# Gate projections two at a time in four tiles of a chunk, and a later place for the product with delta and for the gate

## The edit

The jobs z of slots 12, 14, 0 and 2 of a chunk become two jobs, those of tiles g + 1 and g + 2, and slots 13, 15, 1 and 3 have none. ScalarE follows: two SiLUs behind one another in the four slots, none in the other four, from three buffers in place of two; in slot 0 the SiLUs move from before `exp(4)` to before `exp(5)`, in slot 12 to behind `exp(7)`. On VectorE the product with delta of the tile before goes from behind scan pair 1 to behind scan pair 2, and the gate from between the two scans of pair 2 to between those of pair 3. On TensorE the last state sums and `skip` of the tile before, and the first three sums of the tile, move to slightly later shares of the slot. The order in which SyncE issues its loads is as it was.

```diff
--- before.py
+++ after.py
@@ -36,6 +36,15 @@
 
 def live(c):
     return 0 <= c < NCH
+
+
+def gates_of(c, m):
+    g = c * KE + m
+    if 3 < m < 12:
+        own = (g + 1,)
+    else:
+        own = (g + 1, g + 2) if m % 2 == 0 else ()
+    return [t for t in own if 0 <= t < TILES]
 
 
 def jobs_of(c, m):
@@ -62,8 +71,7 @@
         jobs += [("conv", c + 1, e), ("conv", c + 1, e + 1)]
     if behind and m == 4:
         jobs += [("out", c - 1, 3, 1)]
-    if 0 <= c * KE + m + 1 < TILES:
-        jobs += [("z", c * KE + m + 1)]
+    jobs += [("z", t) for t in gates_of(c, m)]
     if behind and m == 0:
         jobs += [("out", c - 1, 0, 0)]
     if live(c + 1) and m == 13:
@@ -190,7 +198,7 @@
     s_h = [s_hall[:, i] for i in range(4)]
     s_hb = [sb(f"s_hb{i}", [128, 2, TC], F32R) for i in range(3)]
     s_state = sb("s_state", [128, 256], F32)
-    s_sz = [sb(f"s_sz{i}", [128, TC], F32) for i in range(2)]
+    s_sz = [sb(f"s_sz{i}", [128, TC], F32) for i in range(3)]
     s_xm = sb("s_xm", [128, NT, D], F32)
     s_mix = sb("s_mix", [128, 2, KD, TC + 2], BF16)
     s_kk = sb("s_kk", [128, KD, TC], BF16)
@@ -908,32 +916,34 @@
                 if 0 <= g * NP + 2 + k < TILES * NP:
                     exponents(g * NP + 2 + k)
 
+            next_e(0)
+            upto(0.03)
             if 1 <= g <= TILES:
                 state_sum(g - 1, 6)
-            next_e(0)
             upto(0.05)
+            next_e(1)
+            upto(0.12)
             if 1 <= g <= TILES:
                 state_sum(g - 1, 7)
-            upto(0.1)
-            next_e(1)
-            upto(0.17)
+            upto(0.18)
+            next_e(2)
+            upto(0.26)
             if 1 <= g <= TILES:
                 skip(g - 1)
-            upto(0.18)
-            next_e(2)
             upto(0.28)
             next_e(3)
-            upto(0.3)
+            upto(0.34)
             given += held
             if live(c):
                 state_sum(g, 0)
-            upto(0.32)
+            upto(0.36)
             if live(c):
                 state_sum(g, 1)
-            upto(0.4)
+            upto(0.42)
+            next_e(4)
+            upto(0.44)
             if live(c):
                 state_sum(g, 2)
-            next_e(4)
             upto(0.56)
             if live(c):
                 state_sum(g, 3)
@@ -1047,9 +1057,9 @@
 
         def z_silu(g):
             w.wait_ge(*full("z", g))
-            if g >= 2:
-                w.wait_ge(v_gate, g - 1)
-            act.activation(s_sz[g % 2][:], bank("z", g)[:], AF.Silu
+            if g >= 3:
+                w.wait_ge(v_gate, g - 2)
+            act.activation(s_sz[g % 3][:], bank("z", g)[:], AF.Silu
                            ).then_inc(read_sem("z", g), 1)
 
         def x_dbl(c):
@@ -1150,8 +1160,8 @@
                 if ahead:
                     u_silu(c + 1, 2 * m - 8)
                     u_silu(c + 1, 2 * m - 7)
-                if 0 <= g + 1 < TILES:
-                    z_silu(g + 1)
+                for t in gates_of(c, m):
+                    z_silu(t)
 
             if post and m in (7, 8):
                 mix_then("xk", 0, c - 1, 4 * m - 26)
@@ -1191,8 +1201,6 @@
                 r_exp(c - 1, m - 12, 0)
                 r_ln(c - 1, m - 12, 0)
                 r_sigmoid(c - 1, m - 12, 0)
-            if m == 0:
-                silus()
             if post and m in (6, 7):
                 mix_then("xk", 0, c - 1, 4 * m - 24)
                 mix_then("xk", 0, c - 1, 4 * m - 23)
@@ -1208,6 +1216,8 @@
                 norm1(c - 1, 0)
             if kept and m == 1:
                 write_back(c - 1, 0, 0)
+            if m == 0:
+                silus()
             exp(5)
             if post and m == 5:
                 mix_prev(c - 1)
@@ -1230,13 +1240,13 @@
             if live(c - 2) and m == 0:
                 norm2(c - 2, 0)
                 norm2(c - 2, 1)
-            if 6 <= m <= 12:
+            if 6 <= m <= 11:
                 silus()
             exp(7)
             if live(c - 2) and m == 0:
                 norm2(c - 2, 2)
                 norm2(c - 2, 3)
-            if 1 <= m <= 5:
+            if 1 <= m <= 5 or m == 12:
                 silus()
 
         for c, m in SLOTS:
@@ -1339,7 +1349,7 @@
             w.wait_ge(pe_skip, g + 1)
             w.wait_ge(*readout("z", g))
             u = s_u[g // KE % 2][:, g % KE, :]
-            dve.tensor_tensor(out=u, in0=p_Y[:], in1=s_sz[g % 2][:], op=OP.mult
+            dve.tensor_tensor(out=u, in0=p_Y[:], in1=s_sz[g % 3][:], op=OP.mult
                               ).then_inc(v_gate, 1)
 
         def part(c, q, h):
@@ -1429,24 +1439,26 @@
                 mean_var(0, c - 1)
             if early:
                 mixes(c, m, 0, 0)
-            if 1 <= g <= TILES:
-                times_delta(g - 1)
             if on:
                 scans(g, 2, (0,))
             if early:
                 mixes(c, m, 0, 1)
+            if on:
+                scans(g, 2, (1,))
+            if 1 <= g <= TILES:
+                times_delta(g - 1)
+            if on:
+                scans(g, 3, (0,))
             if 1 <= g <= TILES:
                 gate(g - 1)
             if on:
-                scans(g, 2, (1,))
+                scans(g, 3, (1,))
             if not early:
                 mixes(c, m, 0, 0)
             if live(oc) and oq:
                 stats(0, oc, oq, 0)
             if rc == LAST:
                 add_x1(rc, rq, 1)
-            if on:
-                scans(g, 3)
             if not early:
                 mixes(c, m, 0, 1)
             if live(rc):
```

## What the kernel has to compute

```python
u, z = split(x @ in_proj_w.T)                 # 2048 channels each
u = silu(conv4(u))
dt_in, B = split(u @ x_proj_w.T)              # 1 and 16 columns
delta = softplus(dt_in * dt_w + dt_b)
h = exp(A * delta) * h + delta * B            # per step, 2048 x 16 states
y = sum_n(h * B) + u * D_param
y = y * silu(z)                               # the gate
x = layernorm(x + y @ out_w.T + out_b)
r = sigmoid((mu_r * x + (1 - mu_r) * x_prev) @ W_r.T)
k = relu((mu_k * x + (1 - mu_k) * x_prev) @ W_k.T) ** 2
x = layernorm(x + r * (k @ W_v.T))
```

## The kernel as it stood

| what | before |
|---|---|
| time, median (lowest to highest) of 3 | 3242.99 us (3239.28 to 3340.49) |
| the profiled execution's own time | 3249.79 us |
| its span, slowest core (all cores) | 3248.2 us (3220.5 to 3248.2) |
| VectorE busy | 2868.4 us, 88% of the span |
| GpSimd busy | 2695.0 us, 83% |
| TensorE busy | 2589.4 us, 80% |
| ScalarE busy | 2423.7 us, 75% |
| VectorE busy from 1200 to 1600 us | 93% (16.50 to 20.00 in each 20 us) |
| scans, one | 1258 ns, 2048 of them, 2454.8 us |
| multiply by B on GpSimd, one | 2365 ns, 1024 of them, 2396.8 us |
| chain that ended last | VectorE 23%, TensorE 23%, issue 19%, GpSimd 14%, ScalarE 11%, DMA 7% |
| two gates in a row, starts | 1394.39 and 1417.41 us |

### Profiler output for the unedited kernel

One profiled execution on the slowest core, in us unless ns is written; L12 is line 12 of the kernel. 1 busy time (PEld: TensorE's weight loads), 2 busy tenths in 40 slices (PEclk: granted clock), 3 DMA queues, 4 the chain that ended last, 5 costly groups with the idle time before them and its releaser, 6 DMA issues.

```text
span 3248.2 us, 51371 instructions; the slowest of 8 cores (3220.5 to 3248.2 us)
## 1 busy us (share of the span) xinstructions
PE 2589.4 (80%) x12640; PEld 1269.3 (39%) x12640; DVE 2868.4 (88%) x2956; ACT 2423.7 (75%) x3828; POOL 2695.0 (83%) x1220
## 2 busy tenths in 40 slices
PE   6457767878887888878888888888888888867786
PEld 2112223433443344433443334433444334432365
DVE  5567888899989999899999999999999999988874
ACT  3546765688877887688877888788877888766745
POOL 1678998889888998899989898989889898988850
PEclk9667877999999999999999999999999999977898
DMA  7778766755485555755566555755466555663450
GB/s 152 183 168 166 185 143 181 201 156 167 142 214 177 176 149 162 201 176 161 157 197 185 169 160 161 218 168 173 142 214 176 172 157 163 199 181 114 127 184 27
DMA packets 417841, 544.39 MB, mean 168 GB/s; under 512 B 45937, under 2 KB 334606, under 8 KB 412626
## 3 DMA queue, kind: packets, MB, share of 16 engines
q1 hardware_dynamic: 404690, 513.76, 53.3%
q0 software_dynamic: 12864, 27.34, 6.1%
HBM read 406.31 MB, written 176.69 MB: 179 GB/s over the span
## 4 chain that ended last, share of the span: by engine, by line
DVE 23%; PE 23%; issue 19%; POOL 14%; ACT 11%; DMA 7%; SPq 2%; DVEq 1%; ACTq 0%; POOLq 0%
DVE s_hall L1327 20%; PE p_d L651 14%; POOL s_hb L1526 10%; PE p_Y L651 5%; ACT s_dec L971 4%; POOL s_sp L1517 4%; PE p_e L651 3%; DMA dl_rows<-s_sp 2%; ACT L971 2%; DMA s_wb<-wout_bf 1%; DVE s_mix L1398 1%; DMA s_wx<-wx_bf 1%; SPq L432 1%; DVE s_stat L1375 1%; ACT L1052 1%
## 5 line engine op out<-in xcount | busy, mean ns | idle before, releaser
L1526 POOL TENSOR_TENSOR s_hb<-s_hall,s_brep 128x1024 fp32r<-128x1024 f32 x1024 | 2396.8, 2365 | 318.2 <-DVE s_hall L1327 255.6
L1327 DVE TENSOR_TENSOR_SCAN s_hall<-s_dec,s_state,p_B 128x512 f32<-128x512 f32 x2048 | 2454.8, 1258 | 125.1 <-ACT s_dec L971 62.0
L971 ACT ACTIVATE s_dec<-p_e 128x1024 f32<-128x1024 f32 x1024 | 1045.7, 1021 | 522.3 <-PE p_e L651 496.8
L651 PE MATMUL p_Y<-s_hb,s_sel 128*128 128x512 f32 x2048 | 823.1, 491 | 220.5 <-POOL s_hb L1526 217.5
L651 PE MATMUL p_e<-s_x,s_wx 64*128 64x512 bf16 x2048 | 425.4, 407 | 280.3 <-ACT s_dec L971 210.5
L651 PEld LDWEIGHTS p_Y<-s_hb,s_sel 128*128 128x128 f32 x2048 | 368.4, 209 | 428.4 <-issue 398.0
L651 PEld LDWEIGHTS p_e<-s_x,s_wx 64*128 64x128 bf16 x2048 | 113.6, 93 | 684.2 <-issue 684.2
L1517 POOL TENSOR_TENSOR s_sp<-s_f,s_sp 128x1026 bf16<-128x1026 f32 x128 | 272.4, 2128 | 97.5 <-ACT s_sp L1009 93.2
L651 PE MATMUL p_d<-s_xbf,s_wz 128*128 128x512 bf16 x1024 | 302.2, 397 | 0.7 <-DVE s_mix L1398 0.2
L651 PE MATMUL p_d<-s_xbf,s_win 128*128 128x512 bf16 x896 | 267.7, 403 | 4.3 <-ACT s_u L1045 2.8
L971 ACT ACT_TABLE_LOAD x128 | 164.2, 1283 | 48.0 <-PE p_e L651 43.1
(11 more groups left out here) (126 smaller groups left out, 2753.2 us busy)
## 6 DMA issues: line engine op xcount, KB each, us to landing
s_x<-dl_rows SPq DMA_DIRECT2D x512, 256.0 KB, 4.7
dl_rows<-s_sp SPq DMA_DIRECT2D x128, 512.0 KB, 3.0
dl_rows<-s_sp SPq DMA_DIRECT2D x256, 256.0 KB, 3.5
s_wz<-win_bf SPq DMA_DIRECT2D x128, 256.0 KB, 6.0
s_wx<-wx_bf SPq DMA_DIRECT2D x128, 256.0 KB, 4.9
s_win<-win_bf SPq DMA_DIRECT2D x112, 256.0 KB, 4.3
s_wb<-wout_bf SPq DMA_DIRECT2D x15, 1024.0 KB, 7.8
s_wkb<-wv_bf SPq DMA_DIRECT2D x30, 512.0 KB, 6.1
```

The source lines that it names most:

```text
L651: return pe.matmul(out, lhsT, rhs, start=first, stop=last, skip_group_check=True)
L971: act.activation(flat(dec_of(P)), p_e[:], AF.Exp).then_inc(a_exp, 1)
L1327: dve.tensor_tensor_scan(out=h_of(g, p)[:, j, :], data0=dec_of(P)[:, j, :], data1=p_B[:], initial=s_state[:, i:i + 1], op0=OP.mult, op1=OP ...
L1526: pool.tensor_tensor(out=s_hb[P % 3][:], in0=h_of(g, p)[:], in1=s_brep[g // KE % 2][:].unsqueeze(1).to_broadcast([128, 2, TC]), op=OP.mult ...
```

## A guess before measuring

The recurrence was taken to set the pace, with VectorE the fullest engine. Gains of 45 us (product waits) and 9 us (table loads) less 28 us (late weights) gave 26 us gained, 3217 us, range 3180 to 3256 us.

## Timing with the edit

Change in run time: +3.8%.

The changed kernel takes 3366.11 us (median of 4 executions, lowest 3361.84). Beside the executions of the kernel before on the same chip it takes 1.0376 times as long, with a 95% interval of 1.0347 to 1.0405: slower by over 2%. In some executions of the kernels the cores of one die or of both ran at a lower granted clock and took up to 3.3% longer; all ratios, and times given one by one for two or three executions, leave those out, the medians do not.

What follows compares the result with a forecast made beforehand.

Steps and rivals of the forecast that it cites:

- Most of the waits before the product end, and half of their 89.6 us is gained: VectorE's product with delta, behind one more scan pair: most of 68 waits end, half counted as gained, 45 us.
- The wait before the gate stays at 36.8 us: VectorE before the gate: wait unchanged at 36.8 us, as one scan still lies between the two operations.
- The pairing saves 64 table loads, worth 9 us: ScalarE, four slots of eight chunks: 64 table loads saved, 82 us of ScalarE, counted as 9 us gained.
- The late weights cost 4 us in each of seven chunks, 28 us: Slot 0, TensorE: second gate projection's weights, loaded behind three others, cost 4 us in each of seven chunks, 28 us.
- The strongest way to a slower kernel is the later gate, at 3307 us: Gate about 2.5 us later delays first state sum; 0.5 us reaching VectorE in each of 128 tiles gives 3307 us.

Runs made afterwards that it cites:

- the later places alone: Kernel before with only the later product with delta, gate and state sums, gate projections one to a slot: 3339.69 us, 1.03 of before.
- the pairing alone: Kernel before with only the paired gate projections and SiLUs (three SiLU buffers), VectorE's and TensorE's places as before: 3290.68 us, 1.0151 of before.

## Looking back

### Why the prediction was wrong

The forecast was 3217 us, 26 us faster, and the kernel took 3366.11 us, 1.0376 times the time before. The loss has two causes of about the same size, and the main cause of the miss is the one that the forecast did not have.

That one is a displacement. The step that failed is the gain of 45 us for the later product: what else moves in VectorE's list with it was put at nothing. VectorE also runs mixing operations, which read a transposed tile for the feed-forward layer from a bank of PSUM, the memory that TensorE's matmuls write. In slots 7 to 11 the first of them stood behind the gate and ahead of scan pair 3. The change moved the gate into pair 3 and left this operation behind it, so that it now comes after both scans of pair 3, 2.5 us of scans later. TensorE's next feed-forward job takes the bank that this operation reads, so TensorE stands 1.5 to 2.3 us in each of these slots (56.8 us in all at such matmuls, 4.9 us before), and what is behind in its queue comes late: the next exponents, for which exp and then the scans wait, and the first state sum, for which GpSimd waits. With this operation alone put back behind pair 2, the changed kernel took 3298.24 us, 68 us less; with this operation alone made late, the kernel before took 1.0167 of its time.

The second cause was forecast and mis-sized: the late weights of the second gate projection in slot 0. With their load issued first the changed kernel took 3296.49 us, 70 us less. With both put right it took 3236.8 and 3247.2 us, the time of the kernel before: the loss is explained, and of the forecast gains of 45 and 9 us nothing shows in the time.

- **Most of the waits before the product end, and half of their 89.6 us is gained.** The first half held: the wait fell to 33.6 us, and with both repairs to 19.3 us. The gain did not come. From the first gate of chunk 1 to the first gate of chunk 7 VectorE waited, in the kernel before, 45.9 us before the product, 18.1 before the gate, 15.8 for exp and 19.1 for ScalarE's copy of the state ahead of a scan, together 98.9 us. With both repairs these were 5.0, 21.3, 38.1 and 39.9, together 104.3 us. The wait moved from the product into the scans, whole and not by half. In chunk 0 it was otherwise: with the later places alone the gate of its last tile came at 487.3 us in place of 510.4 (means of the eight cores). Why that chunk gains is not shown. No run has the later places with the mixing operation early and without the pairing, so which of the two moves the waits is open.
- **The wait before the gate stays at 36.8 us.** It rose to 68.5 us, but three waits of 11.4, 8.0 and 16.3 us in chunk 0 and at the start of chunk 1 are 35.7 us of this, and each ends 3.55 us after a matmul that had waited for late gate weights. The other 32.8 us are about what was forecast.
- **The pairing saves 64 table loads, worth 9 us.** It saved 62, and ScalarE's busy time fell by 66 us, but its wait for exponents rose from 496.8 to 631.0 us. Tiles 1 to 3 took 65.0 us a chunk with both repairs and 69.1 before; tiles 4 to 6 gave the same back, 74.2 against 69.4. That growth comes mainly with the later places: as the mean of the eight cores tiles 4 to 6 take 70.4 us before, 73.4 with the later places alone and 70.7 with the pairing alone. What in the later places does it is not shown.
- **The late weights cost 4 us in each of seven chunks, 28 us.** The place was right and the size was wrong: 70 us. Three things were missed. The weights come behind the other three loads and are used 13.2 us after issue, and TensorE waits 6.1 to 8.4 us for them from chunk 2 on and 14.5 us at the start of chunk 1. Three more waits, 19.5 us, lie ahead of chunk 1, where the forecast had none. And the wait for the output weights (`s_wb`) that the forecast set against this, 0.2 to 3.9 us a chunk, is not there when the gate weights come first. The right comparison was with the 25.3 us that tile 0 then takes, not with the 27.1 of before; it took 32.6.
- **The strongest way to a slower kernel is the later gate, at 3307 us.** The direction came true, but mainly by another way. Where the mixing operation was put back and the gate left late, the first sum waited 0.20 us for the gate in the slot looked at, and tiles 7 to 11 took 113.7 us, as before. Outside these tiles the later places cost something of their own: alone they took 1.03 of the time before, the late mixing operation alone 1.0167. Whether the gate has a part in that rest is open.

By the Trainium skill, "TensorE: Matmul & The Clock Gate", The mechanism, matmuls start and end in program order, without reordering. The trace agrees: in slot 8 of chunk 4 the state sum had its operands from 1899.03 us on and started at 1901.36, only after the matmul that waited for the mixing operation. By the Trainium skill, "DMA: Bandwidth & Descriptors", Queues, rings and completion order, each DMA engine takes the descriptors of a ring in order, while completion may cross. The trace agrees as to the order: in slot 0 of chunk 5 of the changed kernel four loads issued at 2084.43, 2084.97, 2085.39 and 2085.92 us landed 8.6, 11.2, 12.8 and 13.1 us after their issue, so in the order of issue, the gate weights last. Issued first, the gate weights were not waited for from chunk 2 on.

### What to carry to other kernels

When an operation moves in an engine's list, look at everything between its old and its new place: list what it overtakes and what is carried along behind it, and ask of each who waits for it and what stands behind that waiter in its own queue. Here a 0.7 us operation that is no part of the recurrence held it, because the matmul that needs its PSUM bank sat in TensorE's queue ahead of the next exponents and of state sums. When a job moves a slot earlier, its loads must move with it: look at what is issued ahead of them, and not only at their own size.

A stall on the fullest engine is worth something only if the engines that feed it can run ahead. Add up all its waits before and after, and not the one that was aimed at: here the wait before the product fell from 45.9 to 5.0 us in six chunks, and with the waits for exp, for the state and before the gate the sum went from 98.9 to 104.3 us.

### What the runs showed of the hardware

A change of ScalarE's function table costs here little more than its own instruction. Timeline of the changed kernel, chunk 5:

```profile
2106.53 1.28 ACT L1062 ACT_TABLE_LOAD   x1
...
2107.83 1.08 ACT L1062 ACTIVATE s_sz<-p_d 128x512 f32<-128x512 f32 x2
...
2108.93 1.28 ACT L981 ACT_TABLE_LOAD   x1
...
2110.23 1.02 ACT L981 ACTIVATE s_dec<-p_e 128x1024 f32<-128x1024 f32 x1
```

From the start of a load to the start of the next activation it is 1.30 us both times (2107.83 less 2106.53, 2110.23 less 2108.93). Over the whole kernel ScalarE was idle 0.7 us ahead of the 41 loads for this SiLU, and 0.5 us ahead of its 128 activations. The Trainium skill, "ScalarE: Activation LUTs", What ACT_TABLE_LOAD costs, adds a drain of about 1380 ns to the load, 2.66 us in all; this trace has no such gap, and the measurement decides.
